# Layer 1 of a two-layer spectral convolution: its intermediate in f32 on four row groups, its sums in 32x64 tiles

## The chip, the cores and the metric

The kernel runs on all 8 cores of one Trainium2 chip, one sample of the batch of 8 on each core. Nothing is exchanged between the cores. The metric is the device time of the slowest core, in microseconds (us).

## What is computed

Each layer normalises its input over 32 groups of channels (G), takes a two-dimensional Fourier transform, keeps 16x16 low modes, multiplies each mode by a 64x64 complex matrix, transforms back, and adds a pointwise product and the layer's input.

```python
def _L1_conv_ref(x, conv, skip_kernel, skip_bias):
    w = conv[0] + 1j * conv[1]
    x_ft = jnp.fft.rfftn(x, axes=(-3, -2))
    x_ft_trunc = x_ft[..., :MODES, :MODES, :]
    out_trunc = jnp.einsum('bxyi,xyio->bxyo', x_ft_trunc, w)
    out_ft = jnp.zeros(x_ft.shape[:-1] + (WIDTH,), dtype=x_ft.dtype)
    out_ft = out_ft.at[..., :MODES, :MODES, :].set(out_trunc)
    spectral = jnp.fft.irfftn(out_ft, s=spatial, axes=(-3, -2))
    skip = x @ skip_kernel + skip_bias
    return spectral + skip

x = x + _L0_conv_ref(_gn(x), ...)   # layer 0: two blocks of 16x16 modes, and a silu
x = x + _L1_conv_ref(_gn(x), L1_conv_conv, L1_conv_skip_kernel, L1_conv_skip_bias)
```

x is (8, 256, 256, 64) in f32, so a core's sample has 256 rows (h), 256 columns (w) and 64 channels.

## The kernel before, in words

The program has five stages, each in a block of its own: all engines meet at a block's end. `first_pass` reads x and transforms it; `mixing(0)` multiplies the modes; `layer0_pass` makes the output of layer 0 and, behind it, the statistics and the modes of layer 1; `mixing(1)` and `layer1_pass` are the two stages that change. They run from 253 us to the end of the profile.

**mixing(1).** The normalised modes `modes` (L701, L709) are multiplied by the weights in 8 parts of two mode rows each. Part b is 8 products (L839) into one of four PSUM banks `Op`; VectorE keeps the wanted quarter and writes it to `Ob` (L649). The weights of parts 0 to 5 were loaded ahead; those of parts 6 and 7 come by DMA into the slots of parts 0 and 1, once these are used. ScalarE sums the squares of `Ob` (L773), from which a scale `tau` is made (L730 to L743): it brings the later f16 numbers into range, and the pointwise weights `Wskip` get it too. TensorE joins the parts of `Ob` to rows of the inverse transform in `Jp` (L804), eight mode rows at a time: the first eight behind part 5, the second eight at the end, here on 64 of the array's columns. ScalarE and VectorE copy them out to `Qf` in the tile `rows` (L784, L793, L748), on 32 partitions only, and the bias is added (L750). VectorE also turns the first two of 64 chunks of the layer's input in 32x32 blocks (L593, `turn_tile`): the product with the pointwise weights needs channels on partitions.

**layer1_pass.** It makes the inverse transform in two steps. The first, over one frequency, gives S; the second, over the other, gives sums in PSUM, to which the pointwise product is added.

- *Splitting.* `Qf` is split in three f16 parts: high and low halves and a third copy, on 96 partitions (L527, L549, L545, L546), four groups of 16 channels. 
- *S.* 24 pieces, each of some small products (L565) into a bank; ScalarE rounds the result to f16 (`Sh`, L573) and VectorE takes the difference to f16 (L580), which gives `S16` on 93 partitions. The first 8 pieces come ahead of the loop; the other 16 are placed in the loop by the table `S_AT`, about one a chunk from chunk 4 on. A piece's bank and `Sh` buffer are needed again two pieces later.
- *The loop.* 64 chunks of 512 numbers a partition; four chunks (one per 32-row quarter) are a unit of 1 MB of output. A chunk gets 8 products with S as the stationary and G as the moving operand (L1217, f16). With the fourth chunk of a unit come the 16 pointwise products of all four (L1229, f32, tiles of 32 rows by 64 columns, eight of them at once). Six banks `Rp` hold chunks; chunk t waits until chunk t-6 has been copied out.
- *Out.* ScalarE (L1249), and for 9 of the chunks VectorE (L1280), copy a chunk to one of three `done` buffers with the scale `itau`; SyncE's queue stores each unit (L1198). VectorE also turns chunk t+2 (L593) in step t.

In the profile an f32 product on TensorE is two records (two passes), and each pass of 512 moving columns lasts what the rows below show.

## Time and profile before

| | before |
|---|---|
| median of the runs | 372.36 us (368.81 to 375.91, 2 runs) |
| profiled execution, its own time | 370.12 us |
| its span (slowest core, core 6) | 368.3 us (cores from 357.2) |
| PE busy | 282.0 us, 77% |
| DVE busy | 238.7 us, 65% |
| ACT busy | 179.4 us, 49% |
| POOL busy | 89.0 us, 24% |
| DMA | 87.56 MB, mean 238 GB/s |

The span is the time from the first to the last instruction of the slowest core; the execution's time has 1.8 us more around it. PE is TensorE, PEld its weight loads, DVE VectorE, ACT ScalarE, POOL GpSimd, SP SyncE. PEclk is the clock that TensorE was granted: 1.00 is 2.4 GHz, 0.50 is 1.2 GHz, and a number between them is a mean over stretches at either. Idle time of an engine that does not set the end costs nothing.

### The profile page before, as it was taken

The page shows a single profiled execution, that of the slowest core. Times are in us where ns is not written, and L with a number is a line of the kernel's source. Part 1 is how long each engine was busy: PE and PEld are TensorE (multiplying, and loading weights), DVE is VectorE, ACT ScalarE, POOL GpSimd, SP SyncE. Part 2 cuts the span into 40 slices and gives each one's busy share as a digit, 9 for nine tenths or more (in the row PEclk, how much of TensorE's full clock was granted, in tenths as well). Part 3 has the DMA queues.
Part 4 walks back from the last instruction along what each step waited for, and adds up shares of the span by engine and source line. Part 5 has one row for each costly group of instructions (what it writes and reads, how often), then busy time and mean ns, then how long its engine had stood idle before and what let it go on. Part 6 is the DMA issues. An engine that isn't in the chain of part 4 may idle for free. (4 is left out here: it accounts for less than half of the span.)

```text
span 368.3 us, 7572 instructions; the slowest of 8 cores (357.2 to 368.3 us)
## 1 busy us (share of the span) xinstructions
PE 282.0 (77%) x2932; PEld 175.8 (48%) x2932; DVE 238.7 (65%) x790; ACT 179.4 (49%) x315; POOL 89.0 (24%) x92
## 2 busy tenths in 40 slices
PE   0567866855684699999889999775855978879993
PEld 0112511532341589877667868343335544344441
DVE  0078659947311671487865899796559667677992
ACT  1011511450302956787835645633566477575553
POOL 0000000004000009786848788902001000000000
PEclk9998989896988759999989999988975887698999
DMA  7997999999999946698957773561600085344777
GB/s 191 303 324 253 271 331 335 336 335 335 317 335 333 331 169 178 213 289 228 290 176 231 276 247 122 204 245 20 222 2 0 15 325 235 144 201 198 329 310 310
DMA packets 14232, 87.56 MB, mean 238 GB/s; under 512 B 1812, under 2 KB 2420, under 8 KB 6772
## 3 DMA queue, kind: packets, MB, share of 16 engines
q1 hardware_dynamic: 14196, 87.08, 70.2%
q8 instruction: 23, 0.38, 0.5%
q14 instruction: 13, 0.11, 0.1%
HBM read 68.20 MB, written 18.87 MB: 236 GB/s over the span
## 5 line engine op out<-in xcount | busy, mean ns | idle before, releaser
L1107 POOL TENSOR_TENSOR tiles<-tiles,act_out 128x512 f32<-128x512 f32 x64 | 80.5, 1275 | 28.1 <-ACT act_out L1071 27.5
L998 PE MATMUL Rp<-Wskip,xts 128*128 128x128 f32 x512 | 72.0, 286 | 5.4 <-PEq L601 2.8
L998 PEld LDWEIGHTS Rp<-Wskip,xts 128*128 128x128 f32 x512 | 69.3, 200 | 9.9 <-issue 6.4
L225 DVE BATCH_NORM_STATS2 bst<-tiles 128x6 f32<-128x64 f32 (+1 forms) x352 | 57.4, 242 | 11.1 <-POOL tiles L1107 11.1
L225 DVE BATCH_NORM_STATS2 rows<-tiles 128x6 f32<-128x256 f32 x128 | 42.3, 412 | 28.0 <-DMA tiles<-in_x 27.9
L580 DVE TENSOR_TENSOR S<-Sp,Sh 99x512 f16<-99x512 f32 (+1 forms) x56 | 37.6, 674 | 34.2 <-ACT Sh L573 34.1
L178 PE MATMUL Yp<-tiles,tab 128*64 128x512 f32 x128 | 36.6, 725 | 25.6 <-DMA Rt<-in_tab_r 13.3
L1071 ACT ACTIVATE act_out<-Rp,itau 128x512 f32<-128x512 f32 x64 | 43.7, 685 | 20.1 <-PE Rp L1010 19.0
L573 ACT ACTIVATE Sh<-Sp,tab 99x512 f16<-99x512 f32 (+1 forms) x56 | 38.2, 686 | 21.4 <-PE Sp L565 18.4
L593 DVE STREAM_TRANSPOSE tiles<-tiles 128x512 f32<-128x512 f32 x64 | 41.2, 680 | 0.0
L1229 PE MATMUL Rp<-tiles,Wskip 32*64 32x512 f32 x512 | 39.9, 740 | 0.8 <-DVE tiles L593 0.8
L565 PE MATMUL Sp<-D,rows 96*99 96x64 f16 (+3 forms) x320 | 27.7, 228 | 11.6 <-DVE rows L546 5.9
L465 ACT ACTIVATE xts<-Yp 128x512 f32<-128x512 f32 x16 | 9.6, 597 | 51.4 <-PE Yp L178 51.4
L178 PEld LDWEIGHTS Yp<-tiles,tab 128*64 128x64 f32 x128 | 10.3, 166 | 50.3 <-issue 19.3
L565 PEld LDWEIGHTS Sp<-D,rows 96*99 96x99 f16 (+1 forms) x320 | 23.6, 142 | 21.6 <-DVE S L580 8.4
L1249 ACT ACTIVATE xts<-Rp,itau 128x512 f32<-128x512 f32 x38 | 24.4, 686 | 15.8 <-PE Rp L1229 15.8
L649 DVE TENSOR_TENSOR Ob_m<-Op_m,tab 128x512 f32<-128x512 f32 x16 | 11.1, 692 | 26.3 <-PE Op_m L839 26.3
L1217 PE MATMUL Rp<-G,S 93*128 93x64 f16 x512 | 23.7, 198 | 5.5 <-ACT xts L1249 2.9
L773 ACT ACTIVATE rows<-Ob_m 128x512 bf16<-128x512 f32 x16 | 10.1, 630 | 35.5 <-DVE Ob_m L649 35.0
L1217 PEld LDWEIGHTS Rp<-G,S 93*128 93x128 f16 x512 | 19.5, 101 | 15.2 <-issue 8.1
L1010 PE MATMUL Rp<-S,G 99*128 99x512 f16 x64 | 24.8, 390 | 0.1
L674 POOL TENSOR_TENSOR rows<-Xall,rs_m 128x128 f32<-128x128 f32 x4 | 1.7, 423 | 85.4 <-DVE rs_m L694 85.4
(162 smaller groups left out, 284.1 us busy)
## 6 DMA issues: line engine op xcount, KB each, us to landing
tiles<-in_x SPq DMA_DIRECT2D x11, 2048.0 KB, 19.2
xts<-in_xt SPq DMA_DIRECT2D x32, 512.0 KB, 5.2
out<-xts SPq DMA_DIRECT2D x11, 1024.0 KB, 4.9
tiles<-in_fw SPq DMA_DIRECT2D x4, 2048.0 KB, 18.6
more_weights_ahead<-in_fw SPq DMA_DIRECT2D x3, 2048.0 KB, 33.6
S<-in_conv SPq DMA_DIRECT2D x6, 1024.0 KB, 7.2
out<-rows SPq DMA_DIRECT2D x5, 1024.0 KB, 4.6
xts<-in_fw SPq DMA_DIRECT2D x1, 2048.0 KB, 14.8
```

Of the source, the lines that this page charges most:

```text
L178: last = nc.tensor.matmul(bank[rows * t:rows * t + rows, :], Fh[:, hb, 0:rows], tile[:, hb].rearrange("p (w c) -> p w c", c=C)[:, wide * j ...
L225: return nc.vector.bn_stats(bst[:, st, g, :], tiles.rearrange("p t b (w c) -> p (t b w) c", c=C)[:, :, 2 * g:2 * g + 2])
L565: last = nc.tensor.matmul(bank[0:K3, width * u:width * u + width], Q16[:, o0 + u].rearrange("p a k -> p (a k)"), D16[:, P * half + w0:P * ...
L573: return nc.scalar.activation(Sh[0:K3, n % 2, :].rearrange("p (w o) -> p w o", o=o), bank[0:K3, :].rearrange("p (o w) -> p w o", o=o), ACT ...
L580: return nc.vector.tensor_tensor(S16[0:K3, half, w0:w0 + width, o0:o0 + o], bank[0:K3, :].rearrange("p (o w) -> p w o", o=o), Sh[0:K3, n % ...
L593: return nc.vector.transpose(block, block)
L998: last = nc.tensor.matmul(Rp[ch % BR][:, P * i:P * i + P], xts[:, u % XT, P * wp:P * wp + P], Wskip[:, :], start=i == 0, stop=False)
L1010: nc.tensor.matmul(Rp[t % BR][:, :], G16[0:K3, P * hb:P * hb + P], S16[0:K3, t // HC, w0:w0 + 8, :].rearrange("p w c -> p (w c)"), start=F ...
L1071: nc.scalar.activation(act_out[:, ch % AO, :], Rp[ch % BR][:, :], ACT.Silu, scale=itau[:, 0:1])\
L1107: nc.gpsimd.tensor_tensor(chunk(ch), chunk(ch), act_out[:, ch % AO, :], ALU.add).then_inc(x1_ready, 1)
L1217: nc.tensor.matmul(Rp[t % BR][:, C * wp:C * wp + C].rearrange("p (b h) -> p b h", b=HB), S16[0:K3, t // HC, w0:w0 + 2, :].rearrange("p w c ...
L1229: last = nc.tensor.matmul(Rp[(t - 3 + quadrant) % BR][C * odd:C * odd + C, :].rearrange("p (w b h) -> p w b h", w=8, b=HB), Wq[rows, k, :] ...
```

## The change

In layer 1 S is kept in f32: 31 rows of the transform and a row of zeros on each of four groups of 32 partitions, where before three f16 parts of 31 rows lay below each other. Group j of S holds the column pairs wp with wp mod 4 = j. `Qf4` has the same four groups, each with 16 channels.

- **Join** (`mixing1`): rows are joined in groups of four, at parts 3, 5 and 6, and the last four in two halves. Each product goes to 32 columns of the array, four of them side by side, one per 16 channels, and yields `Qf4` on 128 partitions. Copies out: 4 instructions. The bias comes by 4 small products.
- **Scale**: no squares, no tau. POOL writes `Wskip` directly.
- **Early turns**: six chunks, not two, one behind each of the parts 0 to 5 on VectorE.
- **S**: 256 products in 32x32 tiles ahead of the loop, into all eight banks; ScalarE and VectorE copy four banks each.
- **Loop**: 16 units. A unit's pointwise products come first, then 64 f32 products of S (stationary, 32 rows by 64) with G (64 moving columns), in four steps of 16. In each step every bank takes sums from one row group; a step waits until all of the step before is done (`step_done`). Banks are 8, so a unit waits for the copies of the unit two before it.
- **Out**: VectorE copies one chunk in four and in the last two units two in four; ScalarE the rest; five `done` buffers.
- **Tables**: the f16 table of layer 1 (64 KB) gives way to an f32 one of 256 KB; layer 0's part of the program stays as it was.

```diff
-TURNED_EARLY = 2
+TURNED_EARLY = 6
+JOIN_AT = (3, 5, 6)
+OU = 5
...
+            def columns(k, count, kind):
+                return Jp[2 * kind + (k >= CUT)][:, 16 * k:16 * (k + count)]
...
                     for b in range(PARTS):
+                        if b == PARTS - 1:
+                            v.wait_ge(joined_rows, 1)
+                            nc.vector.tensor_copy(*rows_of(0, CUT, 1))
...
+                        if b < TURNED_EARLY:
+                            turn_tile(b).then_inc(turned_tiles, 1)
+                    v.wait_ge(joined_rows, 2)
+                    nc.vector.tensor_copy(*rows_of(CUT, M - CUT, 1))
...
+                    def join_rows(k, count):
+                        pe.wait_ge(out_v, (k + count) // 2)
+                        for kind in range(2):
+                            for a in range(4):
+                                for g in range(4):
+                                    own = slice(32 * g, 32 * g + 32)
+                                    last = nc.tensor.matmul(columns(k, count, kind)[own], JOIN1[:, R2 * kind:R2 * kind + R2],
+                                                            Ob[:, a, k:k + count, 16 * g:16 * g + 16],
+                                                            start=a == 0, stop=a == 3 and (k > 0 or kind > 0))
...
+                        if b in JOIN_AT:
+                            last = join_rows(4 * JOIN_AT.index(b), 4)
...
+                    join_rows(CUT, 2)
+                    join_rows(CUT + 2, 2).then_inc(joined_rows, 1)
...
         def layer1_pass():
-                BR, OU, LAG = 6, 3, 4
+                BR = 8
...
                 def by_dve(g):
-                    return g // UC >= UNITS // 2 and g % UC == 1 or g == NCH - 1
+                    return g % UC == 1 or g % UC == 3 and g // UC >= UNITS - 2
...
+                    for n in range(2):
+                        for i in range(8):
+                            for g in range(4):
+                                for j in range(4):
+                                    last = nc.tensor.matmul(Rp[4 * n + g][32 * j:32 * j + 32, 64 * i:64 * i + 64],
+                                                            Qf4[32 * g:32 * g + 32, 8 * n + i, :], D4[32 * g:32 * g + 32, j],
+                                                            start=True, stop=True)
+                                if i == 7:
+                                    last.then_inc(s_ready, 1)
+                    for u in range(UNITS):
+                        st, half = u // HB, u % HB
+                        pe.wait_ge(turned_tiles, UC * (u + 1))
...
+                            for quadrant in range(4):
+                                wait_out(pe, UC * (u - 2) + quadrant)
+                        for k in range(2):
+                            for quadrant in range(4):
...
+                                    nc.tensor.matmul(
+                                        Rp[(UC * u + quadrant) % BR][C * odd:C * odd + C, :].rearrange("p (w b h) -> p w b h", w=8, b=HB),
+                                        Wq[rows, k, :], xv[:, odd, k], start=k == 0, stop=False)
+                        if u == 0:
+                            pe.wait_ge(s_act, 4)
+                            pe.wait_ge(s_dve, 4)
+                        for step in range(4):
+                            if step:
+                                pe.wait_ge(step_done[step - 1], 4 * (u + 1))
+                            for i in range(2):
+                                for quadrant in range(4):
+                                    j = (quadrant - step) % 4
+                                    rows = slice(32 * j, 32 * j + 32)
+                                    wp = 4 * i + j
+                                    w8 = MW // 8 * COLUMNS1[st] + 2 * half + i
+                                    for odd in range(2):
+                                        last = nc.tensor.matmul(
+                                            Rp[(UC * u + quadrant) % BR][C * odd:C * odd + C, C * wp:C * wp + C]
+                                            .rearrange("p (b h) -> p b h", b=HB),
+                                            S[rows, 2 * w8 + odd, :], G4[rows, :, quadrant], start=False, stop=i == 1 and step == 3)
+                                    if i == 1:
+                                        last.then_inc(z_ready if step == 3 else step_done[step], 1)
...
+                    for n in range(0, 8, 2):
+                        nc.scalar.activation(*s_out(act, n), ACT.Copy).then_inc(s_act, 1)
...
+                    for u in range(UNITS):
+                        for j in range(UC * (u + 2), min(UC * (u + 3), NCH)):
+                            turn(j)
+                        for g in range(UC * u, UC * u + UC):
+                            if by_dve(g):
+                                nc.vector.tensor_copy(*put_out(v, g)).then_inc(out_dve, 1)
```

TensorE's order at the start of the last pass, before (Sp and Rp are PSUM banks, L565 makes S, L1217 the sums, L1229 the pointwise products):

```order
L565 MATMUL Sp_2<-D,rows 93x64 x16
L565 MATMUL Rp_2<-D,rows 93x64 x16
L565 MATMUL Sp_2<-D,rows 93x64 x16
L565 MATMUL Rp_2<-D,rows 93x64 x16
L1217 MATMUL Rp_2<-G,S_2 128x64 x32
L1229 MATMUL Rp_2<-tiles,Wskip 64x512 x16
L1217 MATMUL Rp_2<-G,S_2 128x64 x8
L565 MATMUL Sp_2<-D,rows 93x64 x8
L1217 MATMUL Rp_2<-G,S_2 128x64 x8
L565 MATMUL Sp_2<-D,rows 93x64 x8
```

And of the change, from the last part of the mixing on (L969 is a part's products, L945 the join, L1332 makes S, L1356 is the pointwise products, L1374 the sums):

```order
L969 MATMUL Op_m<-S_1,rows 8x256 x8
L945 MATMUL Jp_m<-Ob_m,rows 32x64 x32
L969 MATMUL Op_m<-S_1,rows 8x256 x8
L945 MATMUL Jp_m<-Ob_m,rows 32x32 x64
L843 UNCONDITIONAL_BRANCH
L1326 UNCONDITIONAL_BRANCH
L1332 MATMUL Rp_2<-rows 32x64 x256
L1356 MATMUL Rp_2<-tiles,Wskip 64x512 x16
L1374 MATMUL Rp_2<-rows,S 64x64 x64
L1356 MATMUL Rp_2<-tiles,Wskip 64x512 x16
```

All products of S now stand in one run ahead of the loop, and the loop is a strict alternation of 16 pointwise products and 64 sums.

VectorE's order in the same place, before (L580 takes the low half of S, L593 turns a chunk):

```order
L580 TENSOR_TENSOR S_2<-Sp_2,Sh 93x64x8
L593 STREAM_TRANSPOSE tiles<-tiles 128x512
L580 TENSOR_TENSOR S_2<-Sp_2,Sh 93x64x8
L593 STREAM_TRANSPOSE tiles<-tiles 128x512
L580 TENSOR_TENSOR S_2<-Sp_2,Sh 93x64x8
```

And of the change (L1397 copies S, L602 turns, L1405 copies a chunk out):

```order
L1397 COPY S<-Rp_2 128x64x8 x4
L602 STREAM_TRANSPOSE tiles<-tiles 128x512 x6
L1405 COPY xts<-Rp_2 128x16x32
L602 STREAM_TRANSPOSE tiles<-tiles 128x512 x4
L1405 COPY xts<-Rp_2 128x16x32
```

The pieces of S are gone from between the turns; each unit is four turns and one copy.

## Rows read from the trace of the kernel before

**Rows 1.** Windows of core 6: stretch, busy us (records) per engine, PEclk, DMA share, GB/s.
```profile
253.20:272.40 19.20, 14.76 (x162) 6.78 (x162) 11.29 (x30) 10.35 (x27) 1.90 (x8) 0.82 0.35 116
272.40:284.60 12.20, 5.91 (x65) 5.38 (x66) 10.34 (x21) 9.40 (x14) 1.22 (x2) 0.59 0.01 1
284.60:337.30 52.70, 44.02 (x680) 24.48 (x684) 37.64 (x62) 32.52 (x56) 0.00 (x0) 0.80 0.46 181
337.30:362.40 25.10, 23.71 (x480) 11.95 (x480) 19.72 (x32) 13.74 (x24) 0.00 (x0) 1.00 0.75 307
362.40:368.40 6.00, 0.00 (x0) 0.00 (x0) 1.32 (x2) 1.12 (x2) 0.00 (x0) 0.87 0.73 300
```

**Rows 2.** Waits, 284 to 338 us: who waited for whom, us, times, longest.
```profile
DVE S L580 <- ACT Sh L573: 14.9, 8, 3.2
ACT Sh L573 <- PE Sp L565: 12.4, 6, 2.7
PE Sp L565 <- DVE S L580: 5.7, 9, 0.8
```

**Rows 3.** The chain that ended last: start us, us, what.
```profile
297.33 0.54 PE Sp L565 x8
297.87 0.23 PE Rp L1217 x8
298.11 3.20 PE Rp L1229 x32
301.30 0.79 PE Sp L565 x8
302.12 0.69 ACT Sh L573
302.83 0.69 DVE S L580
303.52 0.62 DVE tiles L593
```

**Rows 4.** Timeline of one late unit: start us, us, engine, line, [idle before <-releaser].
```profile
339.20 1.84 ACT L1249 ACTIVATE rows<-Rp,itau 128x512 f32<-128x512 f32 x3 [1.22 <-PE Rp L1229]
339.26 0.75 DVE L1280 TENSOR_SCALAR rows<-Rp,itau 128x512 f32<-128x512 f32 x1 [2.32 <-PE Rp L1229]
339.93 2.48 DVE L593 STREAM_TRANSPOSE tiles<-tiles 128x512 f32<-128x512 f32 x4
340.51 1.97 PE L1229 MATMUL Rp<-tiles,Wskip 32*64 32x512 f32 x32
343.81 1.97 PE L1229 MATMUL Rp<-tiles,Wskip 32*64 32x512 f32 x32
```

**Rows 5.** Timeline, end of mixing(1) and start of the pass.
```profile
264.32 1.05 PE L839 MATMUL Op_m<-S,rows 128*8 128x256 f32 x16 [0.37 <-DMA S<-in_conv]
265.44 0.69 DVE L649 TENSOR_TENSOR Ob_m<-Op_m,tab 128x512 f32<-128x512 f32 x1 [0.73 <-PE Op_m L839]
271.67 0.25 DVE L750 TENSOR_TENSOR rows<-rows,beta 1x64 f32<-1x64 f32 x1
272.44 3.71 ACT L527 ACTIVATE rows<-rows,tau 32x496 f16<-32x496 f32 x5 [0.79 <-PEq L601]
```

**Rows 6.** Lines by source: durations in ns min/median/max, first and last start in us.
```profile
L1229 PE MATMUL Rp<-tiles,Wskip x256: 587/587/639, 337.2 to 361.7; 32*64 32x512 f32 x128
L810 PE MATMUL Jp_m<-Ob_m,rows x16: 219/222/222, 106.2 to 107.1; 128*64 128x64 f32 x16
```

**Rows 7.** Timeline of TensorE, pieces cut by the query's edges.
```profile
347.10 0.68 PE L1229 MATMUL Rp<-tiles,Wskip 32*64 32x512 f32 x8
286.40 2.89 PE L1229 MATMUL Rp<-tiles,Wskip 32*64 32x512 f32 x32
```

**Rows 8.** The last store: its issue in the timeline, and issue to landing of all stores.
```profile
363.82 0.33 SPq L1198 DMA_DIRECT2D out<-xts  x1
DMA to landing us min/median/max: 3.9/4.7/8.6
```

More of the change, by code:

```diff
@@ L100, in dft_tables @@
     d16 = np.concatenate([dh, dh, dl], 0)
-    g16 = np.zeros((2, P, H), np.float16)
+    g16 = np.zeros((P, H), np.float16)
     g = np.concatenate([np.cos(a[:, :M + 1]), np.sin(a[:, 1:M + 1])], 1).T
-    for layer, rows in enumerate((list(range(33)), list(range(16)) + list(range(17, 32)))):
-        gh, gl = split(g[rows])
-        g16[layer, :3 * len(rows)] = np.concatenate([gh, gh, gl], 0)
+    gh, gl = split(g)
+    g16[:3 * len(g)] = np.concatenate([gh, gh, gl], 0)
+    w = np.arange(W)
+    order = np.lexsort((w % 2, w // 8, w // 2 % 4))
+    dg = np.zeros((4, 32, 2, W))
+    dg[:, :, 0] = d[:, order]
+    dg[:, :31, 1] = g[list(range(16)) + list(range(17, 32))]
     join = [np.zeros((3, 4, 32, 2, 2, M)), np.zeros((1, 4, 32, 2, 2, M))]
@@ L593, in turn_tile, with mixing0 @@
             return nc.vector.transpose(block, block)
-        def mixing(layer, ahead, ahead_in):
-            SG = 2 - layer
-            KR = 33 - 2 * layer
-            WS = (5, 6)[layer]
+        def mixing0(ahead, ahead_in):
+            SG = 2
+            KR = 33
+            WS = 5
             MR = 2 * SG
@@ L704, in _ @@
+                    for i in range(4):
+                        last = nc.vector.tensor_scalar(rs[:, i:i + 1], r[:, :], mask[:, 8 + i // 2:9 + i // 2],
+                                                       1.0 - 2 * (i % 2), ALU.mult, ALU.mult)
+                    link(last, "rs")
+                    for a in range(4):
+                        link(scale_sign(nc.vector, a, 0), f"modes{a}")
                         if a == 0:
-                            zeros = [modes[0:C, 0, 0, 0, 0:1], modes[0:C, 1, 0, 1, 0:1]] if layer == 0 else [modes[C * s:C * s + C, 0, s:s + 1] for s in range(2)]
@@ L707, in _ @@
-                            for s, zero in enumerate(zeros):
-                                rows = slice(0, C) if layer == 0 else slice(C * s, C * s + C)
-                                last = nc.vector.tensor_tensor(zero, zero, mr[rows, :], ALU.subtract)
+                            for zero in (modes[0:C, 0, 0, 0, 0:1], modes[0:C, 1, 0, 1, 0:1]):
+                                last = nc.vector.tensor_tensor(zero, zero, mr[0:C, :], ALU.subtract)
                             link(last, f"modes{a}")
-                    if layer == 1:
-                        link(nc.vector.tensor_tensor(Wt[:, :], ident[:, 0:C], ident[:, C:P], ALU.add))
-                        link(nc.vector.scalar_tensor_tensor(out=Wt[:, :], in0=Wd[:, :], scalar=r[:, 0:1], in1=Wt[:, :],
-                                                            op0=ALU.mult, op1=ALU.add), "weights")
-                    else:
-                        link(nc.vector.tensor_scalar(Wt[:, :], Wd[:, :], r[:, 0:1], None, ALU.mult))
+                    link(nc.vector.tensor_scalar(Wt[:, :], Wd[:, :], r[:, 0:1], None, ALU.mult))
@@ L753, in _ @@
                 def _(pool):
-                    if layer == 0:
-                        pool.wait_ge(dv, at["rs"])
-                        for a in range(4):
-                            scale_sign(nc.gpsimd, a, 1).then_inc(signs, 1)
-                    else:
-                        pool.wait_ge(dv, at["weights"])
-                        for quadrant in range(4):
-                            for k in range(2):
-                                rows = slice(32 * quadrant, 32 * quadrant + 32)
-                                last = nc.gpsimd.tensor_copy(Wq[rows, k, :], Wt[32 * k:32 * k + 32, :])
-                        last.then_inc(by_quadrant, 1)
+                    pool.wait_ge(dv, at["rs"])
+                    for a in range(4):
+                        scale_sign(nc.gpsimd, a, 1).then_inc(signs, 1)
                 @block.scalar
@@ L782, in _ @@
                     act.wait_ge(joined_rows, 1)
-                    for to, bank in (*rows_of(0), *rows_of(4), *(rows_of_first() if layer == 0 else ())):
+                    for to, bank in (*rows_of(0), *rows_of(4), *rows_of_first()):
                         last = nc.scalar.activation(to, bank, ACT.Copy)
@@ new lines, in turn @@
+                    def turn(j):
+                        st = j // SCH
+                        if j % SCH == 0 and st >= SLOTS:
+                            v.wait_ge(loaded[SLOT1[st]], 16)
+                        turn_tile(j).then_inc(turned_tiles, 1)
+                    for n in range(1, 8, 2):
+                        nc.vector.tensor_copy(*s_out(v, n)).then_inc(s_dve, 1)
+                    for j in range(TURNED_EARLY, 2 * UC):
+                        turn(j)
+                    for u in range(UNITS):
+                        for j in range(UC * (u + 2), min(UC * (u + 3), NCH)):
+                            turn(j)
+                        for g in range(UC * u, UC * u + UC):
+                            if by_dve(g):
+                                nc.vector.tensor_copy(*put_out(v, g)).then_inc(out_dve, 1)
@@ L1309, in program @@
             first_pass(ahead, ahead_in)
-            mixing(0, ahead, ahead_in)
+            mixing0(ahead, ahead_in)
         with ExitStack() as c:
```

324 lines of the change are left out of this document (177 added, 147 removed).

## Prediction

> **What bounds the kernel now.** I looked first at the windows of core 6, the slowest [rows 1]. The change touches only what comes after 253.2 us. There TensorE is busy in 44.0 of the 52.7 us from 284.6 to 337.3, and in 23.7 of the 25.1 us after it. The two stretches differ in pace, not in busy share. Of the 16 units of output, the first eight take the first stretch (6.6 us a unit) and the last eight, with the first pointwise product at 337.2, the second. There two units stand 3.30 us apart, at 340.51 and 343.81 [rows 4]. PEclk is 0.80 in the first and 1.00 in the second [rows 1].
>
> The second view is the list of waits, which shows why the first stretch is slow: VectorE waits for ScalarE's f16 rounding of S (14.9 us), ScalarE for the product of S (12.4), TensorE for VectorE (5.7) [rows 2]. It is a ring. The third view, the chain, shows a lap of it: product 0.54, sum 0.23, pointwise products 3.20, next product 0.79, rounding 0.69, difference 0.69, turn 0.62 [rows 3]. The loop is therefore bound by the making of S in its first half. In the second half, where S is complete, VectorE is near its limit: four turns take 2.48 us and a copy 0.75, together 3.23 of 3.30 [rows 4].
>
> Ahead of the loop lie 12.2 us (272.4 to 284.6) in which three engines split rows and make the first third of S, with TensorE busy for 5.9 us at a PEclk of 0.59 and DMA at 1 GB/s [rows 1]. Nothing covers this stretch. In mixing(1) the last part's products start at 264.32, its VectorE step at 265.44, but the rows are finished only at 271.67 + 0.25 = 271.92 [rows 5]. DMA has room in all of these stretches: its share in the fast one is 0.75 at 307 GB/s [rows 1], and a store lands a median 4.7 us after issue [rows 8].
>
> **The change, part by part.**
>
> *Mixing.* VectorE gets a turn of 0.62 us [rows 4] behind each of parts 0 to 5; it had idle time between parts, as the next weights set the pace. Part 7 now waits behind part 6's join of four rows: 64 passes of 64 columns on four tiles, 16 rounds. A pass of 64 columns in f32 takes (107.1 - 106.2) / 15 = 0.06 us when 16 of them follow each other on one tile [rows 6]; so 0.9 us. Part 6's VectorE step waits for turn 5, too. Together I put part 7's step 0.6 us later, at 266.0, ending at 266.7. After it stand only two mode rows of join: 64 passes of 32 columns on four tiles, whose issue at 0.0065 us (below) is 0.4 us, plus the drain, and one small copy per engine, 0.3. That is 267.3 in place of 271.92. The turns cost nothing where they fill waits; if that cover were gone they would add up to 4 x 0.62 = 2.5 us.
>
> *S ahead of the loop.* At the block change ScalarE stood idle for 0.79 us before [rows 5]; with 0.7, S begins at 268.0. It is 256 products, 512 passes, on 16 tiles. How fast can passes on different tiles follow each other? Eight pointwise passes span 0.68 us [rows 7] while the first of a unit lasts 0.639 [rows 6], so they start (0.68 - 0.639) / 7 = about 0.0065 us apart. 512 of them are 3.4 us; the array's own time, 32 rounds of 0.06, is less. From below 1.9, from above 512 x 0.06 = 30 us if tiles did not overlap, which the pointwise rows exclude for eight tiles and I take as excluded for 16. The copies, eight on two engines at 0.69 as other PSUM reads [rows 3], follow bank by bank; the last pair ends at 273.0, under unit 0's pointwise products, which start at 271.5. Before, the first sum started at 284.6: the loop starts 13.1 us earlier.
>
> *A unit of the loop.* Pointwise products: 32 passes, four rounds on eight tiles. 1.97 us is four starts plus the last pass's 0.587 and its seven neighbours' 0.05 [rows 4, 6]: (1.97 - 0.64 - 0.05) / 3 = 0.43 a round, 1.72 a unit. That is unchanged. The old 32 sum products go. New are 64 products, 128 passes of 64 columns, in four steps of 32 passes, four rounds on eight tiles. A round is 0.06, and eight issues at 0.0065 give 0.05, so neither hides the other by much: a step's starts take 0.23. A step then waits for the last of the step before: 0.18 (the last starts at 0.18 + 0.05) plus a pass's own 0.22 [rows 6] gives 0.45, and a restart of about 0.05 for the signal and 0.05 for the first weights (0.639 against 0.587 [rows 6]) makes 0.54. Three such and a last of 0.23 are 1.85; the next unit's pointwise products need not wait, since banks are eight. A unit is 1.72 + 1.85 = 3.57 us. Below: if the steps' drains cost nothing, TensorE takes 2.6, and VectorE's 3.23 is then the period. Above: the 1.2 GHz level. The first unit's 32 passes spanned 2.89 us with the clock changing in them [rows 7], 0.92 more than at 2.4 GHz; wholly at the low level rounds double, so a unit takes 3.44 + 3 x 0.80 + 0.46 = 6.3. I take 3.6, near the fast rows, since the ring that held TensorE back is gone and nothing else keeps it waiting: ScalarE needs 3 x 0.69 a unit, VectorE 3.23, a store at 307 GB/s and share 0.75 about 2.6.
>
> *Clock.* TensorE had PEclk 0.59 from 272.4 to 284.6 after sparse work [rows 1], and after mixing it will again start low. I allow unit 0 and some of unit 1 at 1.2 GHz, 3.5 us in all.
>
> *Sum.* 271.5 + 16 x 3.6 + 3.5 = 332.6 for TensorE's end; the old one was 361.7 + 0.59 = 362.3 [rows 6], with 6.0 us of copies and last store behind it [rows 1, 8], which stay. New span 338.6, 29.7 less than 368.3. Against the profiled execution's 370.12 us this gives 340.4. The median of the runs, 372.36, lies 2.2 above that execution, so I predict 341.
>
> **The rivals.**
>
> *The clock alternates* (22 in 100). Between steps the array drains, and from 284.6 to 337.3 a broken rhythm went with a PEclk of 0.80. Against it: TensorE is now at work for all of a unit. With half the units at the low level a unit is near 4.9 and the time 16 x 1.3 = 21 us more, 362; a quarter gives 351.
>
> *The steps' waits cost nothing* (5 in 100): VectorE binds at 3.23, 6 us less, 335. For it speaks only that weights may load early.
>
> *The change does not do what it says* (7 in 100): some unseen wait, such as VectorE's copy coming behind four turns, holds a unit as a piece of S did. At 5.4 a unit the time is 341 + 29 = 370, no change. Against it: the copy has one unit's 3.6 us of slack, since banks are needed two units later.
>
> *Slower: passes have a floor* (3 in 100). If passes of few columns cannot start closer than about 0.03 us, half the same-tile row's 0.06 [rows 6], S takes 512 x 0.03 = 15.4 us, 12 more, a step 32 x 0.03 = 0.96 + 0.3, and a unit 1.72 + 3 x 1.26 + 0.96 = 6.5: 341 + 12 + 46 = 399. It decides from a spacing of about 0.019 us on: S then takes 6 us more and the 64 steps 0.38 more each, together the 30 us gained. Against it stands the eight-pass row at 0.0065 [rows 7], on eight tiles. The Trainium skill (TensorE: Matmul & The Clock Gate, "Wait — 56ns, not 53.3ns?") states that start-to-start of matmuls never drops below about 25 ns however few the columns; by that rule the sum would land beside this rival's. By the row, which shows about 6.5 ns between passes on different tiles, the trace disagrees with it as a limit for the whole engine.
>
> *Slower: the low level throughout* (3 in 100): 6.3 a unit, 16 x 2.7 = 43 less the allowance of 3.5, 381. It needs the steps' gaps to count for more than the dense first half of each unit.
>
> **How the numbers follow.** The forecast (units of 3.3 to 3.9, 333 to 348) has 60 in 100, the other cases the chances above. The range should leave out about 2 in 10: 333 to 358 holds the forecast, the free steps and most of the alternating clock. A measurement of this kernel can tell about 2% from no change, 7 us. Faster: 60 + 22 + 5, and 3 of the 7 of the case in which little happens, 90. Within 2%: 4, and 1 from the floor close to its deciding point, 5. Slower: 5.
>
> **What would show each step.** Mixing: the first 32x32 product (S) near 268. S: 512 passes in about 3.4 us; 12 or more speaks for the floor. Loop start: the first pointwise product near 271.5. Unit: pointwise bursts 3.6 us apart, of which four bursts of sums 0.54 apart; PEclk near 1.00 from the second unit on. VectorE busy for about 3.2 us in each unit and waiting at its copy, not TensorE for VectorE. Stores issued every 3.6 us and the last landing near 338. Wrong would be: a PEclk of 0.8 or less in the loop, a step longer than 0.7 at 2.4 GHz, TensorE waiting for copies, or stores that queue up and end later than 6 us behind TensorE.

## The result, and the profile after

The changed kernel takes 395.76 us (median of 11 runs) where the kernel before, run beside it, takes 369.23 us: ratio 1.071, 95% interval 1.065 to 1.078. It is slower by 7%, where 341 us and a gain had been forecast. Some executions of any kernel, the profiled one of the change among them (384.8 us against 388.7 us, the medians of the two halves of the chip), show one half of the cores at a lower clock and take longer; the ratios leave such executions out. The profiled execution took 392.88 us with a span of 391.1 us on core 7, the slowest; all eight cores lie between 380.6 and 391.1.

First the windows of core 7, cut where its stages change, with the columns of [rows 1]:

```profile
253.30:269.20 15.90, 11.38 (x512) 8.48 (x504) 8.81 (x16) 0.56 (x2) 1.38 (x6) 1.00 0.42 152
269.20:283.50 14.30, 6.82 (x443) 5.70 (x428) 1.31 (x3) 1.20 (x3) 0.00 (x0) 0.53 0.02 5
283.50:385.20 101.70, 80.30 (x2567) 48.85 (x2560) 46.98 (x76) 24.24 (x46) 0.00 (x0) 0.80 0.46 179
385.20:391.10 5.90, 0.18 (x25) 0.04 (x6) 1.29 (x2) 1.08 (x2) 0.00 (x0) 0.57 0.44 181
```

Against [rows 1]: mixing ends near 269, as it should. The second row is S ahead of the loop. It was to take about 3 us and takes 14, with the other engines nearly idle and DMA at 5 GB/s. The third is the loop: 101.7 us for 16 units, 6.35 a unit, at a PEclk of 0.80. TensorE is busy in 80 of them, so 21 us of the loop are idle time of the only engine that sets the pace. The tail of 5.9 us is that of before (6.0).

The timeline of TensorE through S shows what the window hides:

```profile
268.31 1.09 PE L1332 MATMUL Rp<-rows 32*32 32x64 f32 x88 [0.57 <-PEq L843]
272.18 1.97 PE L1332 MATMUL Rp<-rows 32*32 32x64 f32 x128 [2.79 <-issue]
275.64 2.02 PE L1332 MATMUL Rp<-rows 32*32 32x64 f32 x128 [1.49 <-issue]
279.09 1.96 PE L1332 MATMUL Rp<-rows 32*32 32x64 f32 x128 [1.44 <-issue]
282.82 0.90 PE L1332 MATMUL Rp<-rows 32*32 32x64 f32 x40 [1.76 <-issue]
```

The 512 passes come in bursts of 128 (the first 88 and the last 40 share theirs with the stages beside S), 3.45 to 3.73 us from start to start. Inside a burst they are 1.97 / 128 = 0.015 us apart; between bursts TensorE is idle for 1.4 to 2.8 us and waits for no other engine ("issue"). Each pass has its own weight load, so a burst is 256 instructions. Now the list of waits of core 7 from 250 us on, the rows of TensorE that matter (us, times, longest):

```profile
PEld Rp L1374 <- issue: 18.9, 40, 2.3
PEld Rp L1332 <- issue: 9.0, 5, 2.9
PE Rp L1374 <- issue: 7.7, 7, 2.1
PE Rp L1332 <- issue: 7.5, 4, 2.8
PE Rp L1374 <- PE Rp L1374: 7.3, 36, 0.2
PE Rp L1356 <- issue: 5.0, 3, 1.8
```

The ring of [rows 2] is gone as intended: nobody waits for a piece of S in the loop, and TensorE does not wait for copies. But it idles 20.2 us at "issue", in 14 long pieces: 7.5 us of them in S and 7.7 + 5.0 = 12.7 us, in 10 pieces, in the loop. The waits between steps that the change wrote into it cost 7.3 us (36 of the 48 show). The place where instructions come from is in the page's list of DMA queues (packets, MB, share), the first row from the kernel before, the second from the changed one:

```profile
q8 instruction: 23, 0.38, 0.5%
```
```profile
q8 instruction: 40, 0.66, 0.7%
```

0.66 MB in 40 packets is 16.5 KB each. TensorE has 2 x 2,932 records before and 2 x 5,082 after (passes and weight loads); divided by 256 that is 22.9 and 39.7. The packets are TensorE's own program, brought in blocks of 256 instructions, and the bursts of 128 passes are these blocks. In the loop, too, the long pieces stand where a block ends; three of them in a row:

```profile
320.08 0.37 PE L1374 MATMUL Rp<-rows,S 32*64 32x64 f32 x14 [0.61 <-issue]
325.39 0.69 PE L1356 MATMUL Rp<-tiles,Wskip 32*64 32x512 f32 x8 [1.55 <-issue]
330.21 0.37 PE L1374 MATMUL Rp<-rows,S 32*64 32x64 f32 x15 [1.41 <-issue]
```

These blocks come 5.3 and 4.8 us apart. Elsewhere in the loop one came after 4.5 us (362.98 to 367.46) and one after 7.3 (297.51 to 304.80).

Last, the loop. An undisturbed unit, and behind it the start of a disturbed one:

```profile
288.54 0.49 PE L1374 MATMUL Rp<-rows,S 32*64 32x64 f32 x32 [0.22 <-PE Rp L1374]
289.25 0.49 PE L1374 MATMUL Rp<-rows,S 32*64 32x64 f32 x32 [0.22 <-PE Rp L1374]
289.58 2.06 PE L1356 MATMUL Rp<-tiles,Wskip 32*64 32x512 f32 x32
...
293.90 1.93 PE L1356 MATMUL Rp<-tiles,Wskip 32*64 32x512 f32 x21
297.51 1.14 PE L1356 MATMUL Rp<-tiles,Wskip 32*64 32x512 f32 x6 [1.67 <-issue]
```

From 289.58 to 293.90 is a unit at full clock: 4.3 us, with steps 0.71 apart (0.49 of work and 0.22 of idle time). The next one is broken off after 21 passes. What the stalls do to the clock stands in windows of these stretches:

```profile
289.60:293.90 4.30, 3.75 (x180) 2.87 (x162) 3.09 (x5) 1.58 (x3) 0.00 (x0) 1.00 0.41 171
297.50:305.10 7.60, 4.98 (x143) 3.45 (x144) 0.00 (x0) 0.60 (x1) 0.00 (x0) 0.50 0.94 326
305.10:311.80 6.70, 6.18 (x170) 3.41 (x163) 3.09 (x5) 1.08 (x2) 0.00 (x0) 0.50 0.57 230
```

After the stall TensorE stands at 0.50, that is 1.2 GHz, for two units. Such a unit takes 6.7 us even where it is hardly interrupted. Not every stall does this: from 325.4 to 330.5, with two of them beside each other, PEclk is 1.00. In the worse one DMA is at 0.94 and 326 GB/s, with a load and stores under way. So the loop has two prices, the stalls and the low clock: its PEclk of 0.80 means that two fifths of it, some 41 us, ran at 1.2 GHz.

### The profile page after: what moved, and what is told of

Its sections match the earlier page's. It is cut to its first block and busy times, and to the rows that moved or that the text cites. A ratio compares the mean times of both kernels' runs of the same rounds, so it can differ in the third digit from the quotient of the medians.

```text
span 391.1 us, 11736 instructions; the slowest of 8 cores (380.6 to 391.1 us)
## 1 busy us (share of the span) xinstructions
PE 293.4 (75%) x5082; PEld 191.0 (49%) x5082; DVE 219.0 (56%) x750; ACT 141.4 (36%) x251; POOL 87.5 (22%) x90
## 5 line engine op out<-in xcount | busy, mean ns | idle before, releaser
L1374 PE MATMUL Rp<-rows,S 32*64 32x64 f32 x2048 | 43.5, 255 | 16.4 <-issue 7.7
L1374 PEld LDWEIGHTS Rp<-rows,S 32*64 32x64 f32 x2048 | 35.8, 154 | 35.1 <-issue 18.9
L1356 PE MATMUL Rp<-tiles,Wskip 32*64 32x512 f32 x512 | 47.5, 779 | 5.0 <-issue 5.0
L1190 ACT ACTIVATE act_out<-Rp,itau 128x512 f32<-128x512 f32 x64 | 43.7, 684 | 20.2 <-PE Rp L1129 18.7
L602 DVE STREAM_TRANSPOSE tiles<-tiles 128x512 f32<-128x512 f32 x64 | 40.1, 679 | 0.0
L589 DVE TENSOR_TENSOR S<-Sp,Sh 99x512 f16<-99x512 f32 x28 | 19.1, 684 | 19.2 <-ACT Sh L582 19.2
L1356 PEld LDWEIGHTS Rp<-tiles,Wskip 32*64 32x64 f32 x512 | 15.1, 161 | 17.8 <-issue 17.5
L1387 ACT ACTIVATE xts<-Rp 128x512 f32<-128x512 f32 x20 | 10.5, 598 | 31.2 <-PE Rp L1374 31.2
L582 ACT ACTIVATE Sh<-Sp,tab 99x512 f16<-99x512 f32 x28 | 19.1, 687 | 7.0 <-PE Sp L574 4.3
L187 PE MATMUL Fp<-tiles,tab 128*32 128x512 f32 x128 | 17.9, 632 | 2.3 <-POOL tiles L1226 2.3
L1387 ACT ACTIVATE more_done<-Rp 128x512 f32<-128x512 f32 x17 | 9.0, 598 | 29.4 <-PE Rp L1374 29.4
L657 DVE TENSOR_TENSOR Ob_m<-Op_m,tab 128x512 f32<-128x512 f32 x8 | 5.5, 692 | 23.6 <-PE Op_m L807 23.5
```

The costliest lines, as they stand in the source:

```text
L187: last = nc.tensor.matmul(bank[rows * t:rows * t + rows, :], Fh[:, hb, 0:rows], tile[:, hb].rearrange("p (w c) -> p w c", c=C)[:, wide * j ...
L582: return nc.scalar.activation(Sh[0:K3, n % 2, :].rearrange("p (w o) -> p w o", o=o), bank[0:K3, :].rearrange("p (o w) -> p w o", o=o), ACT ...
L589: return nc.vector.tensor_tensor(S16[0:K3, half, w0:w0 + width, o0:o0 + o], bank[0:K3, :].rearrange("p (o w) -> p w o", o=o), Sh[0:K3, n % ...
L602: return nc.vector.transpose(block, block)
L1190: nc.scalar.activation(act_out[:, ch % AO, :], Rp[ch % BR][:, :], ACT.Silu, scale=itau[:, 0:1])\
L1356: nc.tensor.matmul(Rp[(UC * u + quadrant) % BR][C * odd:C * odd + C, :].rearrange("p (w b h) -> p w b h", w=8, b=HB), Wq[rows, k, :], xv[: ...
```

## The experiments

The theory after this reading: TensorE is held by the **supply of its instructions**. A unit of the changed loop has 64 pointwise and 256 sum instructions, 320, where the old one had 128; blocks of 256 came 3.45 us apart at best in S, and later than that in the loop. Rivals: the **steps' waits**, the **time of the small passes** on the array, and the **clock** by itself. The ratios below are to the kernel before, run beside each.

**Fewer instructions, same work and waits.**

```diff
-                                    for odd in range(2):
-                                        last = nc.tensor.matmul(
-                                            Rp[(UC * u + quadrant) % BR][C * odd:C * odd + C, C * wp:C * wp + C]
-                                            ...
-                                            S[rows, 2 * w8 + odd, :], G4[rows, :, quadrant], ...)
+                                    last = nc.tensor.matmul(
+                                        Rp[(UC * u + quadrant) % BR][:, C * wp:C * wp + C]...,
+                                        S[rows, 2 * w8:2 * w8 + 2, :]..., G4[rows, :, quadrant], ...)
```

> The change with the sums made in tiles of 32 rows by 128 columns (both columns of a pair in one product): 32 products a unit in place of 64, the same array time, the same four steps and waits, the same result. Three theories for the loop's 6.3 us a unit. Supply: TensorE gets its instructions in blocks of 256 at most every 3.45 us, as in the making of S (runs of 128 weight loads and 128 passes with 1.5 us of idle time between them); a unit falls from 320 instructions to 192, the idle 'issue' time in the loop goes, a unit is 4.3 us, the time 395 - 16 x 2 = 363 us. Steps: a step's wait costs 0.71 whatever the count; no change, 392 to 398. Clock: the low level comes from the array being thin in the sums; as thin as before, no change, above 385.

Measured: 390.59 us, 1.057 [1.052, 1.061]. The sign of the supply theory came, its time did not (363 us): the instruction queue carries 32 packets instead of 40 and the long "issue" pieces are gone from the loop, yet the time is nearly that of the changed kernel, in the range of the clock rival. The timeline shows the new price:

```profile
297.85 0.67 PE L1373 MATMUL Rp<-rows,S 32*128 32x64 f32 x16
298.69 0.67 PE L1373 MATMUL Rp<-rows,S 32*128 32x64 f32 x16 [0.17 <-PE Rp L1373]
```

A step now takes 0.84, not 0.71: four rounds of four tiles, a round about (0.67 - 0.22) / 15 x 4 = 0.12 (15 starts behind the first, and a pass's own 0.22). With 128 f32 weight columns for 64 moving columns the weight loads set the pace, an explanation that fits but was not isolated. A unit is 5.0 us at full clock (seven of the 16) and mostly 6.5 to 6.7 where part of it runs at 1.2 GHz. The loop takes 97.8 us where 16 x 5.0 would be 80: with no stall in it, the low clock alone costs some 17 us. So the stalls are not the only thing that lowers the clock.

**The steps' waits.** All sums from the row group of their own bank, no wait between steps; the instruction count stays at 320. It leaves out three quarters of each sum and adds one quarter four times.

```diff
                         for step in range(4):
-                            if step:
-                                pe.wait_ge(step_done[step - 1], 4 * (u + 1))
                             for i in range(2):
                                 for quadrant in range(4):
-                                    j = (quadrant - step) % 4
+                                    j = quadrant
```

> The change with every step's sums taken from the row group of its bank and without the waits between steps (it leaves out three quarters of the sum and adds one quarter four times): the same 320 instructions a unit, the same passes in the array. Supply: 320 / 256 x 3.45 = 4.3 us a unit at least, and 1.0 to 1.5 us more where stores slow the blocks; 365 to 385. Steps: 3 x 0.48 = 1.4 us a unit less, 16 x 1.4 = 23, about 372. Only with supply does the idle 'issue' time in the loop grow while the waits PE on PE vanish.

Measured: 390.66 us, 1.053 [1.045, 1.061]. The steps' rival had said 372, the supply theory at most 385, so both times missed. Taking all 48 waits away is worth about 2% of the time, because the passes catch up with the supply and then wait there. The "issue" pieces of the loop grow from 12.7 to 21.4 us, the sign that only the supply theory had named:

```profile
PE Rp L1372 <- issue: 15.1, 10, 3.5
PE Rp L1356 <- issue: 6.3, 3, 2.8
```
```profile
300.33 2.77 PE L1372 MATMUL Rp<-rows,S 32*64 32x64 f32 x107
306.60 0.51 PE L1372 MATMUL Rp<-rows,S 32*64 32x64 f32 x11 [3.50 <-issue]
```

**Both at once** (the two edits together: 192 instructions a unit and no waits; three quarters of each sum are left out again).

> Both of the first two: 32 wide products a unit and no waits between steps (three quarters of the sum left out). Supply and steps together: a unit falls to VectorE's 3.3 us, 16 x (6.3 - 3.3) = 48 us less, 347. If supply does not bind: as the one-group run, 372.

Measured: 365.5 us, 0.985 [0.981, 0.989]. It had been put at 347, with 3.3 us a unit. Each alone gives some 5 us and together they give some 30: either limit left standing keeps gaps in TensorE's work, and with either the loop's PEclk stays near 0.8 (0.81 and 0.83), while with neither it is 1.00 from 308 us on. The timeline is then regular, 3.85 us a unit:

```profile
307.31 1.97 PE L1356 MATMUL Rp<-tiles,Wskip 32*64 32x512 f32 x32
309.21 2.01 PE L1371 MATMUL Rp<-rows,S 32*128 32x64 f32 x64
311.16 1.97 PE L1356 MATMUL Rp<-tiles,Wskip 32*64 32x512 f32 x32
```

**Less work per pass.** 8 moving columns instead of 64 in every sum, which leaves out seven eighths of it:

```diff
-                                            Rp[(UC * u + quadrant) % BR][C * odd:C * odd + C, C * wp:C * wp + C]
+                                            Rp[(UC * u + quadrant) % BR][C * odd:C * odd + C, C * wp:C * wp + 8]
```

> The change with 8 moving columns in place of 64 in each of the loop's sums (it leaves out seven eighths of the sum): the same count of instructions and the same steps, a ninth of the sums' array time. Supply: the time stays within 3 us of the change's, 390 to 396. Array time: four steps of 0.23 us shrink to about 0.05, 0.7 a unit, 11 us less, 384. Clock: a thinner array falls to 1.2 GHz more often, slower than 396.

Measured: 397.87 us (one comparison), no faster with an eighth of the columns. That is past the supply theory's 396 and what the clock rival had named. The mean granted clock fell to between 0.788 and 0.809 on the eight cores (0.860 to 0.899 in the changed kernel); in the loop it is 0.55, with most units at 1.2 GHz and 6.5 us, and the "issue" pieces there shrink to 2.9 us. So this run does not test the supply: at this pace the blocks mostly keep up, and what shorter passes save is given back in the clock. Why the clock stays low here is open.

**The same instruction count in the kernel before.** Its f16 sums cut in four, so 320 instructions a unit, with none of the change in it:

```diff
-                                nc.tensor.matmul(Rp[t % BR][:, C * wp:C * wp + C]...,
-                                                 S16[0:K3, t // HC, w0:w0 + 2, :]..., ...)
+                                for part in range(4):
+                                    own = slice(32 * part, 32 * part + 32)
+                                    nc.tensor.matmul(Rp[t % BR][own, C * wp:C * wp + C]...,
+                                                     S16[0:K3, t // HC, w0 + part // 2, 32 * (part % 2):32 * (part % 2) + 32], ...)
```

> The kernel before with each f16 sum product (L1217, 128 columns of stationary operand) split into four of 32 columns: the same result, 128 sum products a unit in place of 32, so 64 + 256 = 320 instructions a unit, as many as in the change, with no steps and no waits between them, and less array time. Supply: the late units go from 3.30 us to 320 / 256 x 3.45 = 4.3 us or more, with idle 'issue' stretches of 1 to 2 us on TensorE once every 256 instructions; at least 8 us slower, 378 or more. If the count of instructions does not matter: 370.

Measured: 388.32 us (one comparison), where the kernel before, run beside it, has a median of 368.78 over all its executions and 362.0 to 366.7 over those that the ratios use: some 6%, with the same products cut into more instructions. The smaller passes themselves cost little, as a late unit without a gap takes 3.4 us (341.75 to 345.15) for 3.3. 35 packets (2 x 4,468 records / 256 = 34.9), eight "issue" pieces of 7.8 us in the loop, the rest in pace and clock (PEclk 0.78 from 284 to 380), and the same marks appear in the late units that had run at 3.3 us [rows 4]:

```profile
348.78 1.08 PE L1231 MATMUL Rp<-tiles,Wskip 32*64 32x512 f32 x5 [1.67 <-issue]
349.79 1.84 PE L1219 MATMUL Rp<-G,S 93*32 93x64 f16 x123
352.78 0.29 PE L1219 MATMUL Rp<-G,S 93*32 93x64 f16 x5 [1.15 <-issue]
```

5 + 123 passes are again 128 between two "issue" gaps. Sums in f32, row groups and steps have no part in it.

**The changed loop with fewer instructions.** Sums in 64x64 tiles: one product takes two row groups against a block-diagonal G, which is a larger table. 128 passes a unit become 64, four steps become two, and the output is complete.

```diff
-                        for step in range(4):
+                        for step in range(2):
...
-                                            Rp[(UC * u + quadrant) % BR][C * odd:C * odd + C, C * wp:C * wp + C]
-                                            .rearrange("p (b h) -> p b h", b=HB),
-                                            S[rows, 2 * w8 + odd, :], G4[rows, :, quadrant], ...)
+                                            Rp[(UC * u + quadrant) % BR][C * odd:C * odd + C, C * wp:C * wp + 2 * C],
+                                            S[rows, 2 * w8 + odd, :], G4[rows, quadrant], ...)
```

> The change with two row groups taken together in the loop's sums: tiles of 64 rows by 64 columns, G laid out block-diagonally for pairs of groups (128 moving columns), so 32 sum products a unit in place of 64, two steps in place of four, one wait in place of three; the same result. Array time 16 rounds of 0.11 = 1.7 us in place of 0.93. A unit 1.72 + 1.7 + 0.35 = 3.8 to 4.0 us, 192 instructions, no idle 'issue' stretches in the loop. Supply and waits: 284 + 16 x 3.9 + 6 = 352, plus a few us at the low clock level, 350 to 360. If the clock level alone sets the loop: above 380.

Measured: 363.94 us, 0.993 [0.984, 1.002]; some 30 us less than the changed kernel, though not the 350 to 360 that was expected, and against the kernel before no difference that can be told from none. Late in the loop a unit is 4.16 us (336.25 to 340.41), each without a gap:

```profile
334.00 2.32 PE L1378 MATMUL Rp<-rows,S 64*64 64x128 f32 x64
336.25 1.97 PE L1360 MATMUL Rp<-tiles,Wskip 32*64 32x512 f32 x32
338.15 2.32 PE L1378 MATMUL Rp<-rows,S 64*64 64x128 f32 x64
340.41 1.97 PE L1360 MATMUL Rp<-tiles,Wskip 32*64 32x512 f32 x32
```

and the window over these units has a PEclk of 1.00 for 67 us:

```profile
290.00:357.00 67.00, 63.58 (x1492) 36.29 (x1484) 43.09 (x70) 23.14 (x44) 0.00 (x0) 1.00 0.67 265
```

**S in pairs too** (on top of that): 128 products, 512 instructions instead of 1,024.

```diff
-                    for n in range(2):
-                        for i in range(8):
-                            for g in range(4):
+                    for n in range(4):
+                        for i in range(4):
+                            for a in range(2):
                                 for j in range(4):
-                                    last = nc.tensor.matmul(Rp[4 * n + g][32 * j:32 * j + 32, 64 * i:64 * i + 64],
-                                                            Qf4[32 * g:32 * g + 32, 8 * n + i, :], D4[32 * g:32 * g + 32, j],
+                                    last = nc.tensor.matmul(Rp[4 * a + n][32 * j:32 * j + 32, P * i:P * i + P],
+                                                            Qf4[C * a:C * a + C, 4 * n + i, :], D4[C * a:C * a + C, j],
```

> The pairs run, and S itself made in pairs too: tiles of 64 rows by 32 columns with 128 moving columns, 128 products and 512 instructions in place of 256 and 1024; the same result. Supply: S takes two blocks of 3.45 us in place of four, the loop starts 7 us sooner than in the pairs run; 345 to 352. If S was bound by the array: no change, or slower by its doubled array time of 1.7 us.

Measured: 356.65 us, 0.977 [0.959, 0.994], where 345 to 352 was expected. On its slowest core S takes 9.6 us instead of the 15.3 of the changed kernel, and still stands twice at "issue". The longer burst of 2.95 us does not hide the gap behind it, and the blocks are 3.6 and 4.0 us apart:

```profile
269.07 1.52 PE L1338 MATMUL Rp<-rows 64*32 64x128 f32 x88 [0.57 <-PEq L848]
272.67 2.95 PE L1338 MATMUL Rp<-rows 64*32 64x128 f32 x128 [2.08 <-issue]
276.67 1.50 PE L1338 MATMUL Rp<-rows 64*32 64x128 f32 x40 [1.05 <-issue]
```

**Joins in three pieces instead of five** (on top), 400 instructions in place of 656; then the same kernel once more beside the last one.

```diff
-JOIN_AT = (3, 5, 6)
+JOIN_AT = {5: (0, 8), 6: (8, 4)}
...
-                    join_rows(CUT, 2)
-                    join_rows(CUT + 2, 2).then_inc(joined_rows, 1)
+                    join_rows(CUT, 4).then_inc(joined_rows, 1)
```

> The run before, with the mixing's joins in three pieces (eight rows behind part 5, four behind part 6, four at the end) in place of five: 400 instructions in place of 656; the same result. Supply: one block less, up to 3.5 us sooner than the run before, less 0.4 us for a longer last piece. If the join was bound by its data: slower by 0.4.

> The same kernel as the run with pairs in S and loop and with three joins, for an interval: 350 to 359, 3 to 5% faster than the kernel before.

Measured: a median of 359.06 us in the first comparison (353.34 in the profiled execution), where the one without this edit took 356.65, and 357.05 us, 0.972 [0.965, 0.978], in the second. One packet less, and no gain that can be told from nothing.

**Half of the next unit's pointwise products between the two steps**, to cover the wait:

```diff
+                        sums(u, 0)
+                        if u + 1 < UNITS:
+                            pointwise(u + 1, 0)
+                        sums(u, 1)
```

> The kernel with pairs in S and loop and with three joins, whose loop takes 4.15 us a unit at the full clock, with the first half of the next unit's pointwise products put between the two steps of sums: the wait between the steps is covered; the same products and result. Waits: 4 x 0.86 = 3.44 and a little, 3.6 us a unit, 16 x 0.5 = 8 us sooner than the uninterleaved kernel of this call, about 346. If changing between tile shapes costs as much as the wait did (four changes a unit in place of two): no gain.

Measured: 357.25 us, 0.969 [0.964, 0.975], against 357.05 and 0.972 without it, where 346 was expected. The wait is covered and the unit is as long as before:

```profile
312.39 1.10 PE L1373 MATMUL Rp<-rows,S 64*64 64x128 f32 x32
313.42 1.11 PE L1358 MATMUL Rp<-tiles,Wskip 32*64 32x512 f32 x16
314.46 1.10 PE L1373 MATMUL Rp<-rows,S 64*64 64x128 f32 x32
```

Pieces start 1.03 us apart, four to a unit. 16 pointwise passes are two rounds, 0.86 of the 1.72 that 32 take, so a change of tile shape costs about 0.18. The wait covered was worth about 2.25 - 1.72 - 0.18 = 0.35 (2.25 from the sums' start at 334.00 to 336.25 in the loop of 64x64 tiles, 1.72 their own two pieces), as much as the two changes that this order adds to a unit. The Trainium skill (TensorEngine Tiling (Array Packing), "Key Properties") says that the array has to drain when the tiling mode changes; the rows agree, with 0.18 us a change.

**Why blocks come late in the loop.** The changed kernel with only its first five stores; eleven units of output are left out:

```diff
-                        sp.dma_start(to, done[u % OU]).then_inc(stored[u % OU], 16)
+                        if u < OU:
+                            sp.dma_start(to, done[u % OU]).then_inc(stored[u % OU], 16)
```

> The change with only the first 5 of the 16 stores of output issued (11 units of output are left out). If the blocks of TensorE's instructions are slow because they share the DMA engines with the stores (4 to 6 us apart in the loop against 3.45 in the making of S), the later units get faster, 5 us or less, and the time falls by 10 us or more beyond the last store's 5 us. If they come at TensorE's own pace: only the 5 us of the last store, 388 to 392.

Measured: 375.89 us (one comparison), span 374.0, 17 us under the changed kernel's with the same 320 instructions and 40 packets. Of these 3.8 us are the tail behind the loop (2.1 for 5.9), the rest is the loop: 87.3 us (284.6 to 371.9) for 101.7, begun 1.0 us later. While the stores and a last load run, up to 323 us, it has the same stalls as the changed kernel (up to 2.9 us). Behind them DMA stands at 0.02, the stalls left are short (0.4 us at most) and the clock is full, on all eight cores:

```profile
328.00:371.90 43.90, 37.87 (x1536) 25.27 (x1536) 23.60 (x38) 13.69 (x26) 0.00 (x0) 1.00 0.02 4
```
```profile
329.88 1.98 PE L1357 MATMUL Rp<-tiles,Wskip 32*64 32x512 f32 x32
334.14 2.03 PE L1357 MATMUL Rp<-tiles,Wskip 32*64 32x512 f32 x32
338.40 2.03 PE L1357 MATMUL Rp<-tiles,Wskip 32*64 32x512 f32 x32
367.25 2.03 PE L1357 MATMUL Rp<-tiles,Wskip 32*64 32x512 f32 x32
```

The best units take 4.26 us. The eight from 329.88 to 367.25 take 4.67 on average, a block every 4.67 x 256 / 320 = 3.74 us, the upper end of the 3.45 to 3.73 of S, in which DMA does nothing either. A unit of 4.3 us would need one every 3.44: the changed loop at full clock lives on the edge of its supply even with DMA idle. With its stores it gets a block every 101.7 / 20 = 5.1 us (16 x 320 / 256 = 20 blocks), a mean that includes its units at the low clock. So with DMA traffic the blocks come later. How it does so is not shown: the stall that ends at 330.21 in the changed kernel falls where its core's DMA moves nothing. The three steps' waits of each unit are still in this loop and its PEclk is 1.00 for 43.9 us, so in these tiles the waits alone do not lower the clock. The loop in 64x64 tiles needs a block every 4.16 x 256 / 192 = 5.5 us, the kernel before one every 3.3 x 256 / 128 = 6.6.

## Why the prediction was wrong

The span was to be 338.6 and is 391.1: 52.5 us more, 12.0 of them in the start of the loop (283.5 for 271.5) and 40.6 in the loop (101.7 for 16 x 3.6 + 3.5 = 61.1).

- **Mixing: right in its time, partly by luck.** First product of S at 268.3 for 268.0. VectorE's last step came at 264.83, 1.2 us earlier than the 266.0 of the sum, and a late block inside the last join took 1.22 us back; two more such pieces of 0.7 and 1.8 us stand among the mixing products. The turns cost nothing that shows.
- **S ahead of the loop: wrong.** "512 of them are 3.4 us" took the spacing of eight pointwise passes for the price of 512. (The sum, (0.68 - 0.639) / 7, is 0.0059 and not 0.0065, which changes nothing.) Within a burst the spacing is 0.015 us at 1.2 GHz, near twice what was read at 2.4; across blocks it does not hold at all: 283.65 - 268.31 = 15.3 us.
- **A unit of the loop: the failed step.** "A unit is 1.72 + 1.85 = 3.57 us" holds for the first term. The second had two errors. The small one is a size: a restart was put at 0.10 and measures 0.22, and a burst 0.49 for 0.45, so that a step is 0.71 for 0.54 and a unit 4.3 for 3.6; over 16 units that is 68.8 us for 57.6. The large one is the sentence behind it, "nothing else keeps it waiting": the arrival of TensorE's instructions stood in the sum at nothing. Of the 101.7 - 68.8 = 32.9 us left, 12.7 are stalls for blocks in the loop.
- **Clock: the second term that failed.** 3.5 us of low clock were allowed "for unit 0 and some of unit 1"; PEclk is 0.80 over the whole loop. A unit at 1.2 GHz takes 6.7 for 4.3, so two fifths of 101.7 us at that level cost about 40.7 x (1 - 4.3 / 6.7) = 14.6 us, an estimate; the last 5.6 are not assigned. In the loop with five stores the clock is full once the long stalls end, which ties most of the low clock to them. But the clock also fell without them, in the sums of 32x128 tiles and of 8 columns, so a share of it stays without a shown cause. In 64x64 tiles, from 290 to 357, PEclk is 1.00: the forecast's idea that a loop without a broken rhythm keeps the clock was sound and lacked its condition.
- **VectorE, ScalarE, stores, the tail: right.** TensorE does not wait for copies, and 5.9 us lie behind the loop for 6.0.
- **The rivals.** "Passes have a floor", 3 in 100, had nearly every number: S 15.4 us (15.3), a unit 6.5 (6.35), the time 399 (395.8). Its mechanism is not what the rows show: passes start 0.015 us apart in S at 1.2 GHz, under its deciding point of 0.019, and 0.009 in a step (0.49 less the pass's own 0.22, over 31). It is the mean over a block that is high, 3.45 / 128 = 0.027. The Trainium skill's figure of about 25 ns (TensorE: Matmul & The Clock Gate, "Wait — 56ns, not 53.3ns?") lies beside that mean, and the trace disagrees with it as a limit between two passes on different tiles. "The change does not do what it says" named a wait unseen in the profile, and was right in kind, but looked for it at VectorE's copies. "The clock alternates" (4.9 a unit, 362) describes the low stretches and left out the stalls. Two of the signs named for being wrong came: a PEclk of 0.8 or less, and a step longer than 0.7 (0.71). The ring is gone as forecast, but of the 8% that this was to give, the design with fewer instructions in S and loop brings 2 to 3% (0.969 to 0.977).
- **The cause.** The quartered sums (stalls from the count alone), the loop without waits (stalls grow), the 64x64 tiles and the five stores (stalls go) show late instructions as the cause that the sum lacked; S at 15.3 us shows it with nothing else going on.

What should have been done at the time: count the instructions on TensorE. The profile of before has 23 instruction packets for 5,864 records; the order of the changed kernel has 4,300 more, most of them in S and the loop. The Trainium skill (Advanced Engine Details and Errata, "ISA Cache") states that a cache line holds 16 KB, 256 instructions; the 16.5 KB packets and the bursts of 128 agree. In the trace of before no wait of TensorE at "issue" stands in the loop, so the price, 3.45 us a block and more, had to be measured.

## What to carry to other kernels

Cutting a product into small tiles multiplies instructions, weight loads included, and they have a price of their own: divide the instructions of a loop on TensorE by 256 and compare the time between blocks with what was seen here, 3.45 to 3.74 us where DMA is quiet and about 5 (up to 7.3) where it is not, before counting passes. A larger tile can pay even at the price of multiplying by zeros: 64x64 tiles with half of G empty took about 7% off (0.993 against 1.071) the changed kernel. Where two limits stand one above the other, removing either shows little; test them together before dropping a theory.

## What was not expected of the hardware

- TensorE's instructions arrive at best at 3.45 us per 256 with DMA idle, 13.5 ns an instruction, and 4.5 to 7.3 us apart in stalled stretches of a loop that stores 1 MB a unit. Why it is not faster with idle DMA stays open.
- A wait of TensorE on its own products costs 0.22 us beyond the burst, and a change between 32x64 and 64x64 tiles about 0.18 us.
- With 32x128 tiles and regular gaps of 0.17 us, without supply stalls, the clock still fell in nine of 16 units (mostly 6.5 to 6.7 us for 5.0); in 64x64 tiles it stayed at 2.4 GHz, and in the 32x64 tiles of the five-store run it did so with gaps of 0.22 us. What tells these apart was not tried.
